# Patch embedding, state scan and attention of a fused network: beta products on ScalarE, odd state reads on GpSimd, attention values in column groups

## What was changed

In the embedding the product of the weights with beta moves from one GpSimd instruction of 960 elements a chunk to five ScalarE copies of 192 elements with a scale. In the scan, of every second state TensorE's spread of C is copied to SBUF by ScalarE and the read product is made by GpSimd, both placed three steps later in those engines' order; the steps of the first unit are written out. In the attention the value weights are 32 columns for one head and the four heads of a quad go to four groups of 32 output rows; the scores run 13 pairs of heads ahead, keys have 4 slots instead of 3, exponentials 8 instead of 3; q is no longer zero-filled nor the keys filled by DMA (GpSimd clears them); the products for q and k of the last four images move behind the first scores; the early loads of the next stage's weights move into the loop.

```diff
@@ tokenizer
+            act.wait_ge(vec_in, 32)
             for c in range(NCH):
+                act.wait_ge(w_in[c], 16)
+                if c >= 2:
+                    act.wait_ge(w_b_used, c - 1)
+                for k in range(KCH):
+                    f = c * KCH + k
+                    last = nc.scalar.activation(w_b[:, c % 2, k, :], w_raw[:, f, :], ACT.Copy, scale=b_sb[:, f:f + 1])
+                last.then_inc(beta_w, 1)
...
-            pool.wait_ge(vec_in, 32)
-            for c in range(NCH):
-                pool.wait_ge(w_in[c], 16)
-                if c >= 2:
-                    pool.wait_ge(w_b_used, c - 1)
-                nc.gpsimd.tensor_tensor(w_b[:, c % 2], w_raw[:, ks[c], :],
-                                        b_sb[:, ks[c]].unsqueeze(2).broadcast_to([P, KCH, D]),
-                                        ALU.mult).then_inc(beta_w, 1)
@@ state_scan
+                    if j % 2 == 0 and not is_start(u, k):
+                        keep_c(i - 3, twin(u, k, j) - 2, u == 0 and k == 1 and j == 0)
+
+                def keep_c(i, h, first):
+                    act.wait_ge(c_ready, i + 1)
+                    if not first:
+                        act.wait_ge(read_odd, h)
+                    nc.scalar.activation(two(CS[:]), pc[:, :, 0:PIECE], ACT.Copy).then_inc(c_kept, 1)
...
+                def read_twin(i, h, first):
+                    pool.wait_ge(state, i + 1)
+                    pool.wait_ge(c_kept, h + 1)
+                    if not first:
+                        pool.wait_ge(summed_odd, h)
+                    nc.gpsimd.tensor_tensor(CH[:, 1], H[:, 1], CS[:], ALU.mult).then_inc(read_odd, 1)
...
-                    dve.wait_ge(c_ready, i + 1)
-                    if not is_start(u, k) or j >= 2:
-                        dve.wait_ge(summed, i - 1)
-                    nc.vector.tensor_tensor(two(CH[:, s]), two(H[:, s]), pc[:, :, 0:PIECE],
-                                            ALU.mult).then_inc(read, 1)
+                    if s == 0:
+                        dve.wait_ge(c_ready, i + 1)
+                        if not is_start(u, k) or j >= 2:
+                            dve.wait_ge(summed, twin(u, k, j))
+                        nc.vector.tensor_tensor(two(CH[:, 0]), two(H[:, 0]), pc[:, :, 0:PIECE],
+                                                ALU.mult).then_inc(read, 1)
...
-                    pe.wait_ge(read, i + 1)
+                    pe.wait_ge(c_kept if s else read, twin(u, k, j) + 1)
@@ attention
-        kz = [sb(f"kz{s}", [P, HEADS, KEYS], F16) for s in range(3)]
-        VW = HEADS * P
-        v = [sb(f"v{s}", [KT, 2 * VW + P]) for s in range(2)]
+        kz = [sb(f"kz{s}", [P, 2, PAIRS, KEYS], F16) for s in range(SLOTS_K)]
+        v = [sb(f"v{s}", [KT, 2, HEADS, VCOLS]) for s in range(2)]
...
-                last = nc.tensor.matmul(out, v[s][:, c], e[:, i % RING, w], start=first and t == 0,
-                                        stop=end and t == 1)
+                for r in range(4):
+                    last = nc.tensor.matmul(oT[VCOLS * r:VCOLS * (r + 1), g * SEQ:(g + 1) * SEQ],
+                                            v[b % 2][:, t, 4 * g + r, :],
+                                            e[:, (4 * k + r) % SLOTS_E, t * SEQ:(t + 1) * SEQ],
+                                            start=t == 0, stop=t == 1)
...
+            for i in range(2 * LEAD):
+                score(i)
+                if i == HEADS + 1:
+                    turn_peaks(0)
+                if i == HEADS + 3:
+                    make_v(0, 0)
+                    make_v(0, 1)
+                if HEADS + 4 <= i < HEADS + 7:
+                    project(2, (i - HEADS - 4,))
+                if HEADS + 7 <= i < HEADS + 10:
+                    project(3, (i - HEADS - 7,))
             score_turned(0)
             score_turned(1)
...
+            for j in range(PAIRS * BATCH):
+                b, p = divmod(j, PAIRS)
+                more = j + LEAD < PAIRS * BATCH
+                if p == 0 and b + 1 < BATCH:
+                    turn_peaks(b + 1)
+                if j + 2 < PAIRS * BATCH:
+                    score_turned(j + 2)
+                if more:
+                    score(2 * (j + LEAD))
+                if p == 1 and b >= 1:
+                    turn_out(b - 1, 0)
+                if p == 2 and b >= 1:
+                    turn_out(b - 1, 1)
+                if p % 2:
+                    mix(j // 2, 0)
+                if more:
+                    score(2 * (j + LEAD) + 1)
+                if p in (3, 4) and b + 1 < BATCH:
+                    make_v(b + 1, p - 3)
+                if p % 2:
+                    mix(j // 2, 1)
```

More of the change, by code:

```diff
@@ L623, in all_steps @@
             def all_steps(eng, step):
[L626 to L630, removed]
+                for k in range(STATES // 4):
+                    for j in range(4):
+                        step(0, k, j)
+                for u in range(1, UNITS):
+                    for j in range(4):
+                        step(u, 0, j)
+                    with eng.Fori(1, STATES // 4 - 1) as k:
                         for j in range(4):
@@ L748, in step @@
                         spread(pb, u + 1, j - 2, b_ready)
[L749 to L752, removed]
+                    if s == 0:
+                        add_read(0, False)
+                    elif not (isinstance(k, int) and k == 0 and j == 1):
+                        add_odd(twin(u, k, j), False)
+                        if final and j == 3:
+                            add_odd(twin(u, k, j) + 1, True)
                     if final and j == 3 and u < UNITS - 1:
@@ L755, in step, with add_read, add_odd @@
                         open_sum()
+                def add_read(s, last_of_unit):
+                    for g in range(2):
+                        last = nc.tensor.matmul(py[:, g, 0:PIECE], ident[:], CH[:, s, g * PIECE:(g + 1) * PIECE],
+                                                start=False, stop=last_of_unit)
+                    last.then_inc(summed_odd if s else summed, 1)
+                def add_odd(h, last_of_unit):
+                    pe.wait_ge(read_odd, h)
+                    add_read(1, last_of_unit)
                 def open_sum():
@@ L1612, in attention @@
     QKM = 3
-    RING = 3
+    SLOTS_K = 4
+    SLOTS_E = 8
+    LEAD = 2 * PAIRS + 1
+    ROWS = 6 * HD
+    SHIFT = ROWS
     with ExitStack() as ctx:
@@ L1694, in attention @@
         banks = ctx.enter_context(nc.psum_tensor("at_banks", [P, 8, 512], F32))
-        st = [banks[:, s, :] for s in range(RING)]
-        oT = [banks[:, 3 + s, :] for s in range(2)]
+        st = [banks[:, s, :] for s in range(4)]
+        oT = banks[:, 4, :]
         fin = banks[:, 5, :]
         score_ps = banks[:, 6:8, :]
-        v_ps = banks[:, 7, :]
         block = ctx.enter_context(nc.Block())
[L1701 to L1709, removed]
         def tokens(b):
@@ L1731, in spread_q @@
-            def spread_q(g):
+                             qk_lo[:, :, c]).then_inc(stored_lo[g], 16)
+            def spread_q(g, places):
                 c = slice(g * PIECE, (g + 1) * PIECE)
[L1733 to L1737, removed]
-                        sp.dma_start(q[at:at + HD, :, c], src[:, par]).then_inc(q_in[g], 16)
@@ L1740, in spread_k @@
[L1740 to L1748, removed]
+                for i in places:
+                    for par in range(2):
+                        at = 3 * HD * par + HD * i
+                        src = spread[(0, 1, 0)[i], 0:D, c].rearrange("(m a j) t -> j a m t", a=2, j=HD)
+                        sp.dma_start(q[at:at + HD, :, c], src[:, par]).then_inc(q_in[g], 16)
@@ new lines, in spread_k @@
+            def spread_k(b, places):
+                s = b % SLOTS_K
+                if b < SLOTS_K:
+                    sp.wait_ge(cleared_k, b + 1)
+                for i in places:
+                    for par in range(2):
+                        at = 3 * HD * par + HD * i
+                        src = spread[(0, 0, 1)[i], D:2 * D, tokens(b)].rearrange("(m a j) t -> j a m t", a=2, j=HD)
+                        sp.dma_start(kz[s][at:at + HD, par, :, 0:SEQ], src[:, par]).then_inc(k_in[s], 16)
@@ L1762, in _ @@
             sp.dma_start(bk_raw[:], bank_k).then_inc(bank_k_in, 16)
[L1763 to L1768, removed]
+            for s in range(SLOTS_K):
+                sp.dma_start(kz[s][SHIFT:SHIFT + 4].rearrange("p a n k -> p (a n k)"), ones_rows).then_inc(ones_k_in, 16)
@@ L1783, in _ @@
-            spread_k(2)
-            shift_to_q(0)
[L1785 to L1788, removed]
+            store_hi(0)
+            store_lo(0)
+            sp.wait_ge(stored_hi[0], 16)
+            spread_q(0, (0, 2))
+            spread_k(0, (0, 1))
+            sp.wait_ge(stored_lo[0], 16)
+            spread_q(0, (1,))
+            spread_k(0, (2,))
+            store_hi(1)
+            spread_k(1, (0, 1, 2))
@@ new lines, in _ @@
+            store_lo(1)
```

(168 more changed lines are left out.)

350 lines of the change are left out of this document (151 added, 199 removed).

## The computation

```python
# h: (8 images, 164 tokens, 192); 36 patch tokens and 128 text tokens
normed = (tokens - mean) * rsqrt(var + LN_EPS) * ln_gamma + ln_beta   # 3840 wide
h = concat(einsum('bnd,de->bne', normed, w) + b, txt)
...
# state scan: 16 states, over 164 tokens of each image
Bx = B_bar * x_in[..., None]
all_h = associative_scan(h = A_bar * h_prev + Bx, axis=1)
y = sum(C_sel[:, :, None, :] * all_h, axis=-1) + D_param * x
h = h + y
h = h + experts_0(layernorm(h))            # 8 experts, top 2
...
# attention: 12 heads of 16, 64 bank keys and values beside the 164 tokens
k_full = concat([k, bank_k]); v_full = concat([v, bank_v])
attn = softmax(q @ k_full.T / sqrt(16)); out = attn @ v_full
h = h + out
h = h + experts_1(layernorm(h))
```

## The kernel as it stood

| | us |
|---|---|
| median of 3 runs (1006.93 to 1008.11) | 1007.1 |
| profiled execution, its own time | 1007.35 |
| its span | 1005.6 |
| busy over the span: TensorE / VectorE / ScalarE / GpSimd | 660.7 / 657.7 / 357.9 / 256.4 |
| first scan step to last scan step (start times) | 161.8 to 320.7 |
| first to last exponential of the attention (start times) | 603.5 to 725.1 |
| busy in 603.5:725.5 (122.0 us): TensorE / VectorE / ScalarE | 105.72 / 61.95 / 47.30 |
| TensorE's granted clock, mean of the span; in 575:603.5; in 603.5:725.5 | 0.815; 0.68; 0.98 |

### Its profile

One profiled execution on the slowest core, in us unless ns is written; L12 is line 12 of the kernel. 1 busy time (PEld: TensorE's weight loads), 2 busy tenths in 40 slices (PEclk: granted clock), 3 DMA queues, 4 the chain that ended last, 5 costly groups with the idle time before them and its releaser, 6 DMA issues. The chain is left out here.

```text
span 1005.6 us, 14138 instructions
## 1 busy us (share of the span) xinstructions
PE 660.7 (66%) x4088; PEld 449.8 (45%) x4089; DVE 657.7 (65%) x1303; ACT 357.9 (36%) x703; POOL 256.4 (25%) x255
## 2 busy tenths in 40 slices
PE   5915544566687660599991468888850059999990
PEld 5811112222343340376670337777750036666660
DVE  6851316989898779677774755464479955555554
ACT  2110436544451353332222323334362533333332
POOL 3126005545451102144430400000010103333310
PEclk9955556999999575699996668999955569999996
DMA  9000005000000541011114746000090301111105
GB/s 331 8 10 7 0 0 236 0 0 0 1 0 1 219 149 21 17 60 56 55 40 92 159 109 180 14 12 9 1 334 9 155 11 42 43 37 38 41 20 128
DMA packets 44375, 66.53 MB, mean 66 GB/s; under 512 B 19892, under 2 KB 37028, under 8 KB 42148
## 3 DMA queue, kind: packets, MB, share of 16 engines
q1 hardware_dynamic: 36676, 48.40, 15.7%
q0 software_dynamic: 5376, 12.85, 4.3%
q10 hardware_dynamic: 2272, 4.63, 1.5%
HBM read 54.37 MB, written 11.21 MB: 65 GB/s over the span
## 5 line engine op out<-in xcount | busy, mean ns | idle before, releaser
L1432 POOL DMA_INDIRECT y_rows<-e_y,slot_row x56 | 55.3, 988 | 175.9 <-DVE e_y L1547 175.9
L672 POOL TENSOR_TENSOR gated_input<-gate,input_gain 128x656 f32<-128x656 f32 x48 | 75.5, 1572 | 91.0 <-ACT gate L656 84.3
L1517 ACT ACTIVATE e_mh<-e_mt 128x384 f16<-128x384 f32 x112 | 49.0, 488 | 120.2 <-PE e_mt L1488 120.2
L1467 PE MATMUL e_y_ps<-wt,e_mh 128*128 x336 | 86.9, 326 | 3.0 <-DVE e_ml L1578 1.5
L2106 DVE TENSOR_REDUCE at_peak<-at_banks 82x2 f32<-82x456 f32 x96 | 55.8, 624 | 45.0 <-PE at_banks L1877 44.5
L1468 PE MATMUL e_y_ps<-wt,e_ml 128*128 x336 | 82.4, 246 | 0.0
L1915 PE MATMUL at_banks<-at_e,at_v 114*128 114x164 f32 x384 | 80.8, 318 | 1.2 <-ACT at_e L2056 1.2
L695 DVE TENSOR_TENSOR_SCAN state<-decay,driven_ps 128x656 f32<-128x656 f32 x48 | 73.0, 1520 | 6.1 <-DVE driven_ps L685 2.8
L1561 DVE SCALAR_TENSOR_TENSOR e_m<-e_up,e_sg 128x384 f32<-128x384 f32 x56 | 31.2, 558 | 62.1 <-ACT e_sg L1512 62.1
L660 ACT ACTIVATE decay<-ln_delta,a_tanh_bias 128x656 f32<-128x656 f32 x48 | 40.3, 840 | 76.6 <-DVE state L695 76.6
L750 PE MATMUL y_ps<-read_state,ident 128*128 128x328 f32 x192 | 64.1, 458 | 1.4 <-DVE read_state L701 1.4
(11 more groups left out here) (352 smaller groups left out, 1694.1 us busy)
## 6 DMA issues: line engine op xcount, KB each, us to landing
spare<-in_packed SPq DMA_DIRECT2D x4, 1728.0 KB, 8.8
wt<-in_packed SPq DMA_DIRECT2D x4, 1728.0 KB, 13.1
spare<-in_packed SPq DMA_DIRECT2D x4, 1152.0 KB, 9.5
wt<-in_packed SPq DMA_DIRECT2D x4, 1152.0 KB, 11.8
patchT<-in_patches SPq DMA_DIRECT2D x6, 720.0 KB, 9.9
spare<-y_rows SPq DMA_DIRECT2D x16, 240.0 KB
b_up<-in_L_ffn_b SPq DMA_DIRECT2D x1, 3072.0 KB, 11.4
tok_w_raw<-in_L_tok_w ACTq DMA_DIRECT2D x6, 480.0 KB, 9.2
```

Of the source, the lines that this page charges most:

```text
L672: nc.gpsimd.tensor_tensor(W[:, j], R[:, j % 2], G[:, unit_cols(u)], ALU.mult).then_inc(gated, 1)
L1467: nc.tensor.matmul(y_ps[:, 0:2 * D], mh[:, s, c * P:(c + 1) * P], w, start=c == 0, stop=False)
```

## A guess before measuring

Limits were taken per stage: VectorE then TensorE in the embedding, VectorE in the scan, TensorE then VectorE's reductions in attention. 1007.1 - 6 - 19.5 - 32 = about 950 us, range 931 to 972.

## Timing with the edit

New time over old: 0.9594, so faster.

The changed kernel takes 966.55 us (median of 4 runs, 965.34 to 967.94) against 1007.47 us before (4 runs, 1006.93 to 1008.11): ratio 0.9594, 95% interval 0.9575 to 0.9613. That is 40.9 us less, inside the range of 931 to 972 us, 16.6 us above the forecast of 950.

The account below looks back on a forecast made before the run.

Parts of the forecast that it names:

- 6 us in the embedding: Patch embedding: products moved to ScalarE end VectorE's blocked additions; TensorE's chunk becomes the limit; -6 us.
- the attention's term: Attention: value weights of 32 columns in four groups, scores two images ahead; loop 84 to 90 us; -32 us.
- VectorE's reductions as the new limit: Attention loop: VectorE's reductions, 0.62 us for each of 96, set about 10 us an image.
- the fourteen more scores ahead of the loop: Ahead of the attention loop: 14 more scores cost 9 us, paid by the fills and late projections that go.
- the fall of TensorE to half clock in the thinner loop: Attention loop, part of the case for about 1020 us: half clock costs +20 us; slower given 0.02.
- the odd read leaves VectorE, so a pair takes 5.65 instead of 6.48 us: Scan: odd read moves off VectorE, a pair takes about 5.65 instead of 6.48 us; 24 pairs, -19.5 us.
- GpSimd's 5.13 us: Scan: GpSimd's three products of 1.57 us and two resets of 0.21 us fit just inside the pair.

## Looking back

### Why the prediction was right as a whole and wrong in the scan

**The total.** Three gains were forecast: 6 us in the embedding, 19.5 in the scan, 32 in the attention, for 950 us. Measured were 5.1, 1.2 and 33.4 between the same marks of the traces, for 966.55 us. (The scan's gain is 1.2 us in this trace and 3.1 to 3.2 in three other runs of the same scan.) The range held; nearly all of the 16.6 us between forecast and time is the scan.

**The main cause of the measured gain is the attention, and in it the value matmuls.** Their weights became 32 columns wide and four heads write to four groups of 32 output rows. TensorE's busy time in them fell from 80.8 to 23.3 us. The groups did most of that: with wide weights put back alone, in the new order, it was 62.0 us, because the new order already sends them mostly eight records at a time (1.28 us) instead of two or four (0.45 or 0.76 us). (The trace has two records for each of these matmuls.) A quad's sixteen records take 0.77 us, and 2.43 us with wide weights. With wide weights put back alone, the stretch from the first exponential to the next norm took 117.9 us, against 93.6 with the change and 127.0 before: 24.3 us are the narrow groups, 9.1 the new order with the rest of the attention's change. It is the groups working side by side, not only the shorter weight loads: with the same widths and counts, but two heads to a burst, the value matmuls took 34.2 us instead of 23.3 and the stretch 101.4 us, for eight records took 0.76 us in two groups and 0.49 us in four. The Trainium skill, "TensorE: Matmul & The Clock Gate", Part 3 (Packing small matmuls), says that matmuls at different column tiles of the array run concurrently. The trace agrees with that: 0.77 us for sixteen records in four groups against 2.43 us at full width.

**The size of the attention's term was right, the limit behind it was not.** The forecast put the loop at 84 to 90 us with VectorE's reductions as the new limit. The loop took 88.7 us, but VectorE was busy for 58.0 of them and waited for scores; TensorE was busy for 73.9 and waited for ScalarE's exponentials for 13.5 us, together 87.4. In the code the scores have four banks, so the next can be made only when an exponential has freed one; that this is what holds the loop was not tried. So that the forecast size came out is in part luck. Two more steps were named. That the fourteen more scores ahead of the loop would be paid by what goes there held: 50.0 us before, 50.1 after. And the fall of TensorE to half clock in the thinner loop, feared as a loss of 20 us, did not come: its granted clock was 0.94 in the loop, against 0.98 before.

**The step that failed is the scan: "the odd read leaves VectorE, so a pair takes 5.65 instead of 6.48 us", 19.5 us in all.** I added up what each engine has to do and compared GpSimd's 5.13 us with VectorE's 5.65. (24 times the difference is 19.9 us, not 19.5; that is of no weight.) The comparison held: GpSimd's own work was not the limit. What I left out is a ring of waits through one buffer. GpSimd writes the odd read product into the only buffer for it; it must wait until TensorE has summed the product before; TensorE comes to that sum only behind its wait for the next drive and behind the spread of B; the drive follows the odd scan; and the next odd scan overwrites the state that GpSimd reads, so it waits for GpSimd's read. The ring's links by the timeline: scan 1.52, drive 0.85, from there to the start of the sum 0.34, sum 1.27, GpSimd's read 1.57, and the hand-overs between them, 5.90 us from one odd scan to the next (196.03 to 201.93). At the end of each of the three units two such sums follow one another, and VectorE stands 4.6 us in the mean (13.9 in all) where it had stood 1.7. Last, the pairs of the second and third unit took longer than that: past each unit's first pair, 5.89 to 6.48 us from one odd scan to the next, and once 7.57. That one shows that the ring also runs at TensorE's pace. In 218 to 224 us its granted clock was 0.50, a sum took 2.39 us instead of 1.27, and the odd scan waited 1.83 us, the longest of the 18 such waits:

```profile
219.48 2.39 PE L794 MATMUL y_ps<-read_state,ident 128*128 128x328 f32 x4
...
226.56 1.52 DVE L726 TENSOR_TENSOR_SCAN state<-decay,driven_ps 128x656 f32<-128x656 f32 x1 [1.83 <-POOL read_state L704]
```

With a second buffer for the odd product, and nothing else changed, the scan took 150.6 us instead of 161.5 (159.5 and 159.6 in three other runs of the same scan), a pair 5.73 us, and the kernel 955.15 us. With one buffer and the sum only moved ahead of the wait for the drive, the scan took 154.5 us. With the scan of before put back it took 162.7 us, as before. So the ring cost some 9 to 11 us. Some 7 us of the forecast stay missing even without it (12.1 us gained of 19.5): the pair is 5.73 us rather than 5.65 (24 pairs, 2 us), the waits at the three unit ends are 9.1 us against 5.0 before, and the looped steps have gaps of about 0.2 us before drive and scan that the written-out ones of the first unit lack. These parts were read from one timeline and not tried by themselves.

**The embedding held.** VectorE's additions beside GpSimd's product took 1.93 and 2.15 us, without it 0.46 and 0.55. With the product moved to ScalarE, TensorE's chunks, 5.56 us apart (forecast 5.75), became the limit, as forecast. With the product back on GpSimd alone the stretch to the first scan grew by 4.2 us and the kernel took 969.99 us. The other 0.9 us of the 5.1 go with the vectors' arrival 1.0 us earlier, which is not of the change. The Trainium skill, "GPSIMD Engine Reference", section 1 (Specifications), lists GpSimd's SBUF interfaces as shared with VectorE, with contention when a VectorE instruction has two SBUF inputs. The trace agrees for these additions of two SBUF operands; in the scan, where VectorE's drive and even read take one operand from PSUM, they stayed at 0.84 us beside GpSimd.

### What to carry to other kernels

Before an instruction is moved to an idle engine, write down the ring that its buffer closes: who must have read the old content, what that reader waits for in its own order, and whether that leads back to the same instruction. Add the ring's links as you add an engine's work, and take the longer of the two (here 5.90 us a pair against VectorE's 5.73); two buffers, or another place in the reader's order, cut it. Weights far narrower than the array (17 of 128 columns here) were worth splitting over groups of 32 output rows, with consecutive matmuls in different groups and no group deeper than the others.

### What was not expected of the hardware

- The groups of 32 output rows keep a depth of their own. Sixteen records of fp32 matmuls of 164 columns, four to a group, take 0.77 to 0.79 us whether the key halves or the heads come first, when all four groups have work at once; eight in two groups take the same 0.76 us, and eight in four groups 0.49 us (the changed kernel, two deep). Two more in each group thus added 0.28 us, 0.14 each, about what a record costs at full width (sixteen in 2.43 us, 0.15 each).
- A VectorE addition beside GpSimd's product of 960 elements is not slowed in proportion to its size: those of 192, 288 and 384 elements took 1.95, 1.93 and 2.13 us instead of 0.35, 0.46 and 0.55, each some 1.5 to 1.6 us more. It looks like being held until the product ends: the addition of 288 elements at 20.14 us ended at 22.07, 0.32 us after the product (19.31 to 21.75). The addition just ahead of it, at 19.35, took its usual 0.75 us, so not every one that overlaps a product is held.
